# Mamba block: the routed rows' sum inside the constants block, two of sixteen products on GpSimd

### Which function is being tuned?

```python
# layer 0: attention, then a mixture of experts; layer 1: Mamba, then RWKV channel mix
x = x + gb * (shared + routed)              # end of layer 0; routed = sum over the top 2 experts
h = layernorm(x) * (1 + ca) + sa            # layer 1, Mamba
A_tilde = exp(dt[..., None] * A)            # 16 states per channel
h_new = a * h + bt * uu[..., None]          # the scan, once per state
y = einsum('bln,blen->ble', C_proj, h)      # the product with C of each state, summed over states
x = x + ga * (((y + u * D) * silu(z)) @ W_out.T)
```

### What was edited?

`combine` goes; its transfers, sums and additions are put into the constants block. VectorE adds tiles 0 to 3 before the constants, 4 to 11 after `diag`, 12 to 15 at the end; TensorE makes sums 0 to 10, then the two products of the constants, then sums 11 to 15. The four buffers of routed rows lie in Mamba's M and tp. In Mamba the products of states 10 and 13 are made on GpSimd, from a copy Cs of the spread row that ScalarE takes out of PSUM; the convolution of a tile is moved to the end of the GpSimd body before.

```diff
-    combine(nc, S, rows_out)
+    S.rows_out = rows_out
@@ the block of Mamba's constants
+            routed = ([M[:, 2 * i:2 * i + 2, :]... for i in range(2)] + [tp[:, 2 * i:2 * i + 2, :, :]... for i in range(2)])
+                @block.sync
+                def _(sp):
+                    for t in range(NT):
+                        if t >= DEEP:
+                            sp.wait_ge(sum_done, t - DEEP + 1)
+                        sp.dma_start(routed[t % DEEP], S.rows_out[...]...).then_inc(took[t % DEEP], 16)
@@ VectorE
                     nc.vector.memset(...)
+                    for t in range(4):
+                        routed_sum(t)
                     dve.wait_ge(expd, 1)
                     dve.wait_ge(filled, 3)
...
                         last = nc.vector.tensor_scalar(diag[:, k, :], S.ident[:], cst[:, k:k + 1], None, ALU.mult)
                     after(last)
+                    for t in range(4, NT - 4):
+                        routed_sum(t)
                     nc.vector.tensor_copy(sel[:], sel0[:])
...
+                    for t in range(NT - 4, NT):
+                        routed_sum(t)
@@ TensorE
+                    for t in range(NT - 5):
+                        sums(t)
                     pe.wait_ge(vstep, 5)
...
+                    for t in range(NT - 5, NT):
+                        sums(t)
@@ Mamba's tiles
+        BY_POOL = (10, 13)
+        Cs = sb("Cs", [P, MT])
                 def spread_c(t, par, k):
-                    pe.wait_ge(m_done, t * NST + (k - 1 + M0))
+                    pe.wait_ge(*bank_read(t, k - 2))
                 def accumulate(t, par, k):
-                    pe.wait_ge(m_done, t * NST + (k + 1 + M0))
+                    pe.wait_ge(*product_done(t, k))
@@ ScalarE
+                def copy_c(n, par, k):
+                    act.wait_ge(cb_done, n * NST + (k + 1))
+                    act.wait_ge(mp_done, n * NP + (i + NP))
+                    nc.scalar.copy(Cs[:], psC[:, k % 2, :]).then_inc(cc_done, 1)
                             decay(*ahead(n, par, k + L_DECAY))
+                            if (k + L_COPY) % NST in BY_POOL:      # L_COPY = 6
+                                copy_c(*ahead(n, par, k + L_COPY))
@@ GpSimd
+                def times_c(n, par, k):
+                    pool.wait_ge(cc_done, ...)
+                    pool.wait_ge(k_done, n * NST + (k + 1 + K0))
+                    pool.wait_ge(acc_done, n * NST + (k - 3 + AC0))
+                    nc.gpsimd.tensor_tensor(M[:, k % 4, :]..., K[:, k % 4, :, 1:ROW], Cs[:]..., ALU.mult).then_inc(mp_done, 1)
-                        convolve(n + 1)
                         small_log(n + 1)
                         dt_out(n + 1, 1 - par)
+                        times_c(n, par, 10)
                         inputs(n + 1, 1 - par)
+                        times_c(n, par, 13)
                         skip_part(n, par)
+                        convolve(n + 2)
@@ VectorE
                             scan(*ahead(n, par, k + L_SCAN))
-                            times_c(*ahead(n, par, k + L_TIMES))
+                            if (k + L_TIMES) % NST in BY_DVE:
+                                times_c(*ahead(n, par, k + L_TIMES))
```

More of the change, by code:

```diff
@@ L1505, in _ @@
                         turn(j * 4 + u, u, (j * 2 + u // 2) * (16 * SUB))
[L1508 to L1551, removed]
 ROW = SEQ + 1
@@ L1560 @@
 L_DECAY, L_SCAN, L_TIMES, L_SPREAD, L_SUM = 8, 6, 5, 6, 4
+L_COPY = 6
 def mamba_weights(nc, ctx, w, S):
@@ L1650, in mamba @@
             some = pre.enter_context(nc.sbuf_tensor("some", [P, 1], F32))
-            with nc.Block() as block:
+            DEEP = 4
+            routed = ([M[:, 2 * i:2 * i + 2, :].rearrange("p a (b k c) -> p (a b) k c", b=2, k=2) for i in range(2)]
+                      + [tp[:, 2 * i:2 * i + 2, :, :].rearrange("p a s (k c) -> p (a s) k c", k=2) for i in range(2)])
+            sum_done, routed_done = map(sem, ["s_sum_done", "s_routed_done"])
+            took = [sem(f"s_took{i}") for i in range(DEEP)]
+            with nc.Block() as block:
+                @block.sync
[3 more added lines that the diff above has]
+                            sp.wait_ge(sum_done, t - DEEP + 1)
+                        sp.dma_start(routed[t % DEEP], S.rows_out[2 * t * MT:2 * (t + 1) * MT, :].rearrange(
+                            "(s p k) c -> p s k c", p=P, k=2)).then_inc(took[t % DEEP], 16)
                 @block.gpsimd
@@ L1690, in after, with routed_sum @@
                         dve.wait_ge(vstep, n[0])
+                    def routed_sum(t):
+                        dve.wait_ge(sum_done, t + 1)
+                        for s in range(SPT):
+                            x = S.X[:, (t * SPT + s) * SEQ:(t * SPT + s + 1) * SEQ]
+                            last = nc.vector.scalar_tensor_tensor(x, psC[:, t % 2, s * SEQ:(s + 1) * SEQ],
+                                                                  S.mod[0][:, GB, t * SPT + s:t * SPT + s + 1], x,
+                                                                  ALU.mult, ALU.add)
+                        last.then_inc(routed_done, 1)
                     nc.vector.memset(wdt[RDT:P, :], 0.0)
@@ L1717, in _, with sums @@
                     after(nc.vector.tensor_scalar(any_small[:], some[:], 0.5, None, ALU.is_gt))
+                    for t in range(NT - 4, NT):
+                        routed_sum(t)
                 @block.tensor
                 def _(pe):
+                    def sums(t):
+                        at = t % DEEP
+                        pe.wait_ge(took[at], 16 * (t // DEEP) + 16)
+                        if t >= 2:
+                            pe.wait_ge(routed_done, t - 1)
+                        for s in range(SUB):
+                            cols = psC[:, t % 2, s * P:(s + 1) * P]
+                            for k in range(2):
+                                last = nc.tensor.matmul(cols, routed[at][:, s, k, :], S.ident[:], start=(s == 0 and k == 0),
+                                                        stop=(s == SUB - 1 and k == 1))
+                        last.then_inc(sum_done, 1)
+                    for t in range(NT - 5):
+                        sums(t)
                     pe.wait_ge(vstep, 5)
@@ L1727, in mamba @@
                  "taps_done", "conv_step", "conv_done", "sz_done", "u_done", "e_done", "poly_step", "poly_done", "big_done", "x_read", "series",
-                 "blend_done", "dtx_done", "dd_done", "d_done", "w_done", "a_done", "cb_done", "k_done", "m_done", "acc_done",
+                 "blend_done", "dtx_done", "dd_done", "d_done", "w_done", "a_done", "cb_done", "k_done", "mv_done", "mp_done", "cc_done", "acc_done",
                  "g_done", "gd_done", "gu_done", "ys_done", "yo_done", "o_done", "x_done", "small_step"]
@@ L1732, in mamba, with product_done, bank_read @@
          taps_done, conv_step, conv_done, sz_done, u_done, e_done, poly_step, poly_done, big_done, x_read, series,
-         blend_done, dtx_done, dd_done, d_done, w_done, a_done, cb_done, k_done, m_done, acc_done,
+         blend_done, dtx_done, dd_done, d_done, w_done, a_done, cb_done, k_done, mv_done, mp_done, cc_done, acc_done,
          g_done, gd_done, gu_done, ys_done, yo_done, o_done, x_done, small_step) = [
              ctx.enter_context(nc.semaphore("s_" + n)) for n in names]
-        K0, M0, AC0, X0, YS0, GU0 = ADEEP, 4, 4, 1, 2, 1
+        BY_POOL = (10, 13)
+        BY_DVE = tuple(k for k in range(NST) if k not in BY_POOL)
+        NP, NV = len(BY_POOL), len(BY_DVE)
+        K0, AC0, X0, YS0, GU0 = ADEEP, 4, 1, 2, 1
+        Cs = sb("Cs", [P, MT])
+        def product_done(t, k):
+            if k < 0:
+                t, k = t - 1, k + NST
+            if k in BY_POOL:
+                return mp_done, t * NP + (BY_POOL.index(k) + 1 + NP)
+            return mv_done, t * NV + (BY_DVE.index(k) + 1 + NV)
+        def bank_read(t, k):
+            if k < 0:
+                t, k = t - 1, k + NST
+            if k in BY_POOL:
+                return cc_done, t * NP + (BY_POOL.index(k) + 1 + NP)
+            return mv_done, t * NV + (BY_DVE.index(k) + 1 + NV)
         SERIES = 4
@@ L1921, in decay @@
                                          scale=negA[:, k:k + 1]).then_inc(a_done, 1)
+                def copy_c(n, par, k):
+                    i = BY_POOL.index(k)
+                    act.wait_ge(cb_done, n * NST + (k + 1))
+                    act.wait_ge(mp_done, n * NP + (i + NP))
+                    nc.scalar.copy(Cs[:], psC[:, k % 2, :]).then_inc(cc_done, 1)
+                nc.scalar.copy(S.spare[:, 6:7], S.eps[:, 0:1]).then_inc(cc_done, NP)
                 nc.scalar.preload_act_table_set("natural_log_exp_and_others")
@@ L2008, in skip_part @@
                                             ).then_inc(gu_done, 1)
+                def times_c(n, par, k):
+                    pool.wait_ge(cc_done, n * NP + (BY_POOL.index(k) + 1 + NP))
+                    pool.wait_ge(k_done, n * NST + (k + 1 + K0))
```

(13 more changed lines are left out.)

### What did one profiled run look like?

How to read it: one execution, slowest core, us unless ns; L and a number is a source line. 1 busy time by engine, 2 the same in 40 slices (tenths; PEclk the granted TensorE clock), 3 DMA queues, 4 the chain that set the end, 5 groups by cost and what they waited for, 6 DMA issues and landing times. The chain is left out here.

```text
span 2099.8 us, 34964 instructions
## 1 busy us (share of the span) xinstructions
PE 1714.4 (82%) x10299; PEld 1039.5 (50%) x10299; DVE 1453.4 (69%) x2845; ACT 1268.8 (60%) x2117; POOL 710.9 (34%) x827
## 2 busy tenths in 40 slices
PE   6799999999999997667629999657888888888777
PEld 4566666666666664344417777532333333333232
DVE  3455555555555553577766777437999999999788
ACT  2355555555555554566637777327777777776688
POOL 0122212222122222255555777324334334333122
PEclk9799999999999999788859999877999999999899
DMA  6222222222222230311142333420000000000001
GB/s 223 68 63 69 71 67 71 65 67 71 69 71 65 66 72 20 52 41 40 39 90 79 98 94 95 135 68 1 1 0 1 1 1 1 0 1 1 0 35 45
DMA packets 124348, 111.17 MB, mean 53 GB/s; under 512 B 26224, under 2 KB 116400, under 8 KB 123568
## 3 DMA queue, kind: packets, MB, share of 16 engines
q1 hardware_dynamic: 110560, 88.04, 16.8%
q0 software_dynamic: 9216, 19.02, 2.8%
q10 hardware_dynamic: 4496, 3.36, 0.8%
HBM read 31.51 MB, written 28.51 MB: 29 GB/s over the span
## 5 line engine op out<-in xcount | busy, mean ns | idle before, releaser
L554 POOL TENSOR_SCALAR_AFFINE_SELECT prob<-prob 128x512 f32<-128x512 f32 x256 | 163.4, 638 | 653.5 <-ACT prob L502 653.5
L502 ACT ACTIVATE prob<-psT 128x768 f32<-128x768 f32 x256 | 207.5, 811 | 230.2 <-PE psT L343 228.9
L2072 DVE TENSOR_TENSOR_SCAN K_s<-A_s,psD_s 128x514 f32<-128x514 f32 x262 | 319.1, 1218 | 23.0 <-ACT A_s L1920 21.1
L1800 PE MATMUL psY_s<-M_s,diag 128*128 128x512 f32 x520 | 267.4, 596 | 0.0
L595 DVE TENSOR_REDUCE mx<-psS 128x2 f32<-128x256 f32 x256 | 108.4, 423 | 179.2 <-PE psS L328 178.1
L1786 PE MATMUL psC_s<-Ch,sel_s 128*128 128x512 f32 x262 | 147.5, 564 | 88.2 <-DVE M_s L2080 83.5
L1333 POOL DMA_INDIRECT rows_out<-yr_b,slot_b x160 | 163.0, 1019 | 85.4 <-issue 50.7
L1920 ACT ACTIVATE A_s<-dtx,negA 128x512 f32<-128x512 f32 x264 | 181.0, 711 | 0.2
L1786 PEld LDWEIGHTS psC_s<-Ch,sel_s 128*128 128x128 f32 x262 | 49.5, 189 | 265.5 <-DVE M_s L2080 261.7
L598 DVE TENSOR_REDUCE mx<-psS 128x2 f32<-128x512 f32 x256 | 174.3, 681 | 0.0
L2080 DVE TENSOR_TENSOR M_s<-K_s,psC_s 128x512 f32<-128x512 f32 x261 | 172.6, 661 | 0.0
(11 more groups left out here) (383 smaller groups left out, 4254.0 us busy)
## 6 DMA issues: line engine op xcount, KB each, us to landing
Q<-Qh SPq DMA_DIRECT2D x512, 64.0 KB, 2.0
Q<-Ql SPq DMA_DIRECT2D x256, 64.0 KB, 2.0
rows_b<-rows_in SPq DMA_DIRECT2D x44, 260.0 KB, 2.8
routed<-rows_out SPq DMA_DIRECT2D x16, 512.0 KB, 4.7
out<-X SPq DMA_DIRECT2D x16, 256.0 KB, 2.0
X<-in_x SPq DMA_DIRECT2D x1, 3584.0 KB, 16.5
rows_out<-yr_b,slot_b POOLq DMA_INDIRECT x160, 2.4
rows_in<-tails SPq DMA_DIRECT2D x8, 256.0 KB, 6.3
```

The source lines that it names most:

```text
L502: nc.scalar.activation(prob[:, p % 4, :], psT[:, 0:768], ACT.Exp).then_inc(exp_done, 1)
L554: nc.gpsimd.affine_select(out=near, in_=near, compare_op=ALU.is_ge, fill=zero, base=0, pattern=[[0, 2], [0, 2], [1, P]], channel_multiplier=-1
L1800: nc.tensor.matmul(psY[:, par, :], diag[:, k, :], M[:, k % 4, :], start=(k == 0), stop=(k == NST - 1)).then_inc(acc_done, 1)
L2072: nc.vector.tensor_tensor_scan(K[:, k % 4, :, :].rearrange("p s t -> p (s t)"), A[:, k % ADEEP, :, :].rearrange("p s t -> p (s t)"), steps ...
```

### How long did it take before?

| | |
|---|---|
| median of 3 runs | 2104.63 us (2104.46 to 2108.76) |
| profiled execution, its time | 2101.58 us |
| profiled execution, its span | 2099.8 us |
| busy over the span: PE, DVE, ACT, POOL | 82%, 69%, 60%, 34% |
| routed rows, first transfer issued to last sum added | 1345.66 to 1381.10 us |
| constants block, to Mamba's first product | 1381.38 to 1395.4 us |
| granted TensorE clock, 1382 to 1402, 1402 to 1430, 1700 to 1736 us | 0.54, 0.56, 1.00 |
| busy in 1700 to 1736 us (36 us): PE, DVE, ACT, POOL | 29.53, 34.56, 26.42, 14.81 us |

### Faster or slower?

The kernel now needs 0.92% less time.

| | before | after |
|---|---|---|
| median | 2106.7 us (4 runs, 2104.46 to 2108.87) | 2086.99 us (4 runs, 2085.15 to 2087.52) |
| ratio, 95% interval | | 0.9908 (0.9896 to 0.9921) |
| span of the profiled execution | 2099.8 us | 2085.7 us |

The account below looks back on a forecast made before the run. VectorE was taken to pace Mamba's tiles and TensorE the routed sums. Savings of 18.6 (products), 8.7 (join) and 2 us (clock at Mamba's opening) sum to 29.3, giving 2075.3 us; predicted 2075 us, range 2064 to 2086.

Parts of the forecast that it names:

- the late product of state 10: Mamba's tiles: GpSimd's product of state 10 would end some 1.3 us before scan 14 needs K's buffer back.
- TensorE has slack: Mamba's tiles: TensorE was said to have slack while VectorE sets the pace; no size given.
- state 13: Mamba's tiles: GpSimd's product of state 13 would end about 1.3 us before TensorE wants it.
- this very chain: Mamba's tiles: GpSimd's late products and ScalarE's copies hold TensorE, VectorE waits over 2 us more than saved; about 2110 us; slower 0.03.
- the opening of Mamba: Mamba's first products, 2.05 to 2.08 us a pair, may run at about half that; up to 8 us, counted as 2.
- The price of a product: Mamba's tiles: a VectorE product delays the next scan by 0.58 us; two fewer in 16 tiles save 18.6 us.
- some 0.9 us a tile: Mamba's tiles: VectorE's wait for the decay right after ScalarE's table loads, several steps from the two copies, stays.
- The join: Routed sums joined with constants: GpSimd's part and waits hide behind the sums; block ends near 1386.5 instead of 1395.2, saving 8.7 us.
- the one at `diag`: Joined block: with two PSUM banks TensorE runs out while VectorE makes diag and its forerunners, a stall of about 3 us.
- the one at `sel`: Joined block: TensorE stalls another 1 to 2 us at sel and csT.

### Why was the forecast too low by 12 us?

**The main cause.** The forecast of 2075 us missed by 12: 2.1 us of that are the kernel before, whose median came out at 2106.7 us and not at 2104.63, and 9.6 us were not saved. The change saved 19.7 us (2106.7 to 2086.99), not 29.3, because handing two of Mamba's sixteen products to GpSimd shortened the 16 tiles by 8.1 us (534.35 to 526.23) instead of 18.6. TensorE sums the states in order, and GpSimd could make the product of state 10 only behind dt, which waits for VectorE's blend. TensorE stood still for 2.6 us a tile (42.3 us in all); in 11 of the 16 tiles its granted clock fell from 1.00 to 0.50 in that pause or up to 1.3 us behind its end, and stayed there for over 3 us. The matmuls behind took up to twice their time (2.08 us a pair instead of 1.02 to 1.12), the spread rows came late, and VectorE, which had never waited for one, waited 5.5 us in all for them and 1.7 us for `Ch`, the rows of C before they are spread; its waits for decays hardly changed (21.1 to 22.8 us). Against the forecast VectorE lost about 0.65 us of the 1.16 it should have gained in a tile. The proof is a kernel that differs from the changed one only in five superfluous matmuls per tile, put at the start of the pause: TensorE still waited 1.5 us a tile, but the clock stayed at 1.00 from the second tile on, the tiles took 517.73 us together, and the kernel 2076.67 us.

**The step that failed.** The prediction checked the late product of state 10 against the scan that needs its buffer four states later, and then said that TensorE has slack. The first was right, for no scan waited for it. For state 13 it had checked the product against TensorE, and TensorE's matmuls never waited for that one; for state 10 it had not. That TensorE has slack was true of busy time (29.5 of 36 us), but a sum in a queue is due at its own time: before the change VectorE had finished the product of state 10 by the time it began the blend. Moved behind the blend and dt, the product ended 3.3 us after the blend's start (1713.98 against 1710.68 us), 2.5 us after TensorE was ready for it. The prediction named this very chain, TensorE held by GpSimd's products, as the way to a slower kernel, priced it as over 3 us of lost time a tile or nothing, and gave it 0.03; it happened at about a fifth of that price.

**The clock.** The prediction used the clock at the opening of Mamba and not inside the tiles. At the opening it counted 2 us and 1.6 were found, as two products ran at the full clock and the rest at half. That was partly luck: in three other kernels with this opening only the first product ran at the full clock, and from it to the first copy into psD_s they took 33.45 to 33.67 us, where the changed kernel took 32.73 and the one before 34.28. A pause that cost little by itself was paid for in what followed it, as the matmuls behind it took up to twice their time. The Trainium skill, TensorE: Matmul & The Clock Gate, section "Part 1: The HAM clock gate", says that the throttled state is the default and activity releases it, with the two levels 1.2 and 2.4 GHz; the granted clocks of 0.50 and 1.00 here agree.

**The price of a product.** A product delays the next scan by 0.58 us, and 32 of them are 18.6 us: right. With the clock held, the 16 tiles became 16.6 us shorter by the superfluous matmuls, and 16.0 with GpSimd's product and VectorE's blend both moved earlier. The remaining 2 us are about as much as a kernel lost that has all products on VectorE and ScalarE's two copies made but not read: its tiles took 536.95 us against 534.49 without the copies. Of these 2.5 us only 0.9 are waits for decays; most of the rest is a longer gap behind the copy into psD_s, and its cause is open. The prediction let VectorE's wait for decays stay, and it did (21.1 and 22.8 us); its "some 0.9 us a tile" is one tile's wait, while the 13.3 us for decays in the twelve tiles of its row are 1.1.

**The join.** 8.7 us forecast (from an end at 1395.2 us, where the profile has 1395.44), 9.3 in the traces; with the join alone the kernel took 2093.33 us, 11.0 less than before, the opening's gain included. Of the two stalls foreseen the one at `diag` is 2.77 us (3 forecast), the one at `sel` only 0.31 (1 to 2 forecast), where VectorE kept up with TensorE's sums. But the stall at `diag` was priced without the clock, and that it cost only itself was luck: in three of the six profiled executions with this block the clock fell to 0.50 in it, and the 32 matmuls behind it took 5.15 to 6.72 us instead of 3.81. It is the same omission as in the tiles.

**GpSimd's effect on VectorE.** The prediction left it out, and in the change it was absent: VectorE's scans took 1217 ns in the mean, as before (1218). It appeared when the product of state 10 was moved ahead of dt to end TensorE's wait. The blend, whose two tensors are in SBUF, then lay beside it and grew from 668 to 1174 ns in the median; the tiles took 32.75 us although the clock stood at 1.00. With the blend one step earlier it took 684 ns and the 16 tiles fell from 524.15 to 518.31 us together. The Trainium skill, GPSIMD Engine Reference, section "1. Specifications", says that GpSimd shares its SBUF interfaces with VectorE and contends with its instructions that have two SBUF inputs; this case agrees, and the instructions that have one operand in PSUM kept their length.

### What carries over to other kernels?

When work goes to an idle engine, do not only ask when the old owner or the buffer needs it: walk down the in-order queue of every engine that reads the result, and compare its turn with the earliest time at which the new owner can be ready, with all that stands ahead in the new owner's queue. A pause on TensorE like those seen here (2.50 to 2.77 us) is to be priced with the clock of what follows, in some executions if not in all, and independent matmuls, even useless ones, can bridge part of it. When two engines are brought to overlap, look for instructions on VectorE with two operands in SBUF.

### What did the runs show of the hardware that was not expected?

- The length of TensorE's pause did not decide alone whether the clock fell: after a pause of 2.50 us it was at 0.50, after one of 2.74 us in another tile of the same run at 1.00. The pause of 2.77 us at `diag` cost the clock in three of six executions of the same code.
- In ten of the 11 tiles the clock fell only at the end of the pause or up to 1.3 us behind it, when TensorE was already at work again.
- After the fall the clock was at 0.50 through a stretch in which TensorE was busy all the time (1715 to 1717 us), and then went back to 1.00.
- VectorE's instruction with two SBUF operands does not look slowed down beside GpSimd's, but held up until GpSimd's had ended. In one pair it started at 1545.07 us, took 1.19 us and ended 0.55 us after GpSimd's; in another it started later within GpSimd's (1578.04 us, GpSimd's 1577.28 to 1578.48), took only 0.98 us and ended 0.54 us after it. No experiment tested this.
- With the same code ahead of the change, the first transfer of routed rows was issued anywhere from 1345.66 to 1355.27 us in seven profiled executions.
